# The first microseconds of a four-block transformer kernel: one wait removed, loads reordered, weight preparation handed to GpSimd

### What is the reference?

```python
def _L0_attn_ref(x, A, Wb, bb, Wc, bc, Wd, bd, Wdelta, bdelta):      # x: (32, 256, 128)
    delta = jax.nn.softplus(jnp.einsum('btc,ch->bth', x, Wdelta) + bdelta)
    A_log = -jax.nn.softplus(A)
    A_bar_log = delta * A_log
    B_bar = delta * (jnp.einsum('btc,ch->bth', x, Wb) + bb)
    A_log_cum = jnp.clip(jnp.cumsum(A_bar_log, axis=1), -20.0, 20.0)
    A_log_cum_shifted = jnp.concatenate([jnp.zeros_like(A_log_cum[:, :1, :]), A_log_cum[:, :-1, :]], axis=1)
    B_shift = B_bar * jnp.exp(-A_log_cum_shifted)
    h = jnp.exp(A_log_cum) * jnp.cumsum(B_shift, axis=1)
    return jnp.einsum('bth,hc->btc', h, Wc) + bc + jnp.einsum('btc,cd->btd', x, Wd) + bd
...
x = _layernorm(x + _L0_attn_ref(x, ...), axis=-1)   # scan block
x = _layernorm(x + _L0_ffn_ref(x, ...), axis=-1)    # r = sigmoid(xr W_r), k = relu(xk W_k)^2, r * (k W_v)
x = _layernorm(x + _L1_attn_ref(x, ...), axis=-1)   # linear attention with batch norm over all tokens
x = _layernorm(x + _L1_ffn_ref(x, ...), axis=-1)    # 32 routed experts, top 6, and a shared one
```

### Which lines change?

Five edits. GpSimd no longer waits for `rows_in` ahead of its steps, and `center_late` on VectorE, which uses those tables, goes from step 0 to step 3. The loads of `scan_cols`, `wc_rows` and `wc_tall` are issued by ScalarE on its own queue; on SyncE's, `cols` and the late `squares` go ahead of the last two parts of x. The centring of `wd`, `wst` and `wc4` goes to GpSimd, but for the three row sums, which stay on VectorE (now negated, so that the mean is added). TensorE's `y` goes ahead of `delta_pre` of part 3. The warm-up multiplies go from 4 to 6.

```diff
@@ -193,6 +193,7 @@
         th = two("tanh_half_r", (P, TT, D))
         z = [sb(f"z{k}", [P, TT, D]) for k in range(3)]
         x2k = two("x2_tok", (P, TT, D + 1))
+        wst_part = z[2][0:STK, 0, :]
         n2 = Norm2(ctx, nc)
 
 
@@ -223,7 +224,7 @@
             "gram_mm", "x2_turned", "x2_copied", "x2_kept", "gram_out"))
         raw_mm, late_ready, weights_turned = sem("raw_v_mm"), sem("late_step"), sem("weights_turned")
 
-        WARM1 = 4
+        WARM1 = 6
         DEPTH = 6
         NJ = NCH
         JW = 2 * NB * P // NJ
@@ -266,15 +267,13 @@
             half = UTOK // 2
             e.dma_start(wproj[:, :], t["wproj"]).then_inc(wproj_in, 16)
             e.dma_start(xT[:, 0:half], t["xT"][:, 0:half]).then_inc(x_in[0], 16)
-            e.dma_start(scol[:, :], t["scan_cols"]).then_inc(scol_in, 16)
             e.dma_start(m["sq"][:, 0:EARLY, :], t["squares"][:, 0:EARLY, :]).then_inc(early_in, 16)
-            e.dma_start(wst_raw[:, :], t["wc_rows"]).then_inc(wst_in, 16)
-            e.dma_start(wc4_raw[:, :], t["wc_tall"]).then_inc(wc4_in, 16)
             e.dma_start(xT[:, half:UTOK], t["xT"][:, half:UTOK]).then_inc(x_in[1], 16)
-            for u in range(1, NU):
-                e.dma_start(xT[:, u * UTOK:(u + 1) * UTOK], t["xT"][:, u * UTOK:(u + 1) * UTOK]).then_inc(x_in[u + 1], 16)
+            e.dma_start(xT[:, UTOK:2 * UTOK], t["xT"][:, UTOK:2 * UTOK]).then_inc(x_in[2], 16)
             e.dma_start(m["cols"][:, :], t["cols"]).then_inc(cols_in, 16)
             e.dma_start(m["sq"][:, EARLY:, :], t["squares"][:, EARLY:, :]).then_inc(sq_in, 16)
+            for u in range(2, NU):
+                e.dma_start(xT[:, u * UTOK:(u + 1) * UTOK], t["xT"][:, u * UTOK:(u + 1) * UTOK]).then_inc(x_in[u + 1], 16)
             e.dma_start(m["bp"][:, :], t["bp"].broadcast_to([P, P])).then_inc(rows_in, 16)
             e.dma_start(m["ebias"][:, :], t["e_bias"].broadcast_to([P, NE])).then_inc(rows_in, 16)
             e.dma_start(m["gateT"][:, :], t["gateT"]).then_inc(rows_in, 16)
@@ -435,7 +434,7 @@
             e.wait_ge(edges_set, EDGES)
             steps([
                 (3, r_pre), (("later", 5), b_pre), (("part", 0, 19), raw_v), (("part", 1, 0), b_pre),
-                (("part", 1, 19), raw_v), (("part", 3, 0), delta_pre), (("part", 2, 1), b_pre), (0, y), (3, value),
+                (("part", 1, 19), raw_v), (("part", 2, 1), b_pre), (0, y), (("part", 3, 0), delta_pre), (3, value),
                 (("part", 4, 1), delta_pre), (1, turn_x1), (("part", 0, 4), turn_weights), (2, k_pre), (6, gram),
                 (6, turn_x2)
             ])
@@ -529,7 +528,10 @@
                 e.wait_ge(x2_turned, c + 1)
                 e.activation(m["x2T"][:, c * CH:(c + 1) * CH], X1[:, :], ACT.Copy).then_inc(x2_copied, 1)
 
+            e.dma_start(scol[:, :], t["scan_cols"]).then_inc(scol_in, 16)
             e.preload_act_table_set("natural_log_exp_and_others")
+            e.dma_start(wst_raw[:, :], t["wc_rows"]).then_inc(wst_in, 16)
+            e.dma_start(wc4_raw[:, :], t["wc_tall"]).then_inc(wc4_in, 16)
             e.wait_ge(scol_in, 16)
 
             e.activation(acol[:, 0:1], scol[:, 2:3], ACT.Abs).then_inc(s_a, 1)
@@ -698,41 +700,20 @@
             e.wait_ge(a_ready, 3)
             soft_max(0)
 
-            e.wait_ge(early_in, 16)
-            e.tensor_tensor(wd_sum[:, :], sq("Wd"), sq("ident"), ALU.add).then_inc(wd_ready, 1)
+            e.wait_ge(wd_ready, 1)
+            e.tensor_reduce(mean_d[:, :], wd_sum[:, :], AX.X, ALU.add, negate=True).then_inc(wd_ready, 1)
             e.wait_ge(wst_in, 16)
-            e.tensor_reduce(mean_c[:, :], wst_raw[:, :], AX.X, ALU.add).then_inc(wst_ready, 1)
-            e.wait_ge(wd_ready, 1)
-            e.tensor_reduce(mean_d[:, :], wd_sum[:, :], AX.X, ALU.add).then_inc(wd_ready, 1)
+            e.tensor_reduce(mean_c[:, :], wst_raw[:, :], AX.X, ALU.add, negate=True).then_inc(wst_ready, 1)
+            e.wait_ge(wc4_in, 16)
+            e.tensor_reduce(mean_c4[:, :], wc4_raw[:, :], AX.X, ALU.add, negate=True).then_inc(wc4_ready, 1)
             soft_add(0)
-            e.wait_ge(wd_ready, 2)
-            e.tensor_scalar(mean_d[:, :], mean_d[:, :], 1.0 / D, None, ALU.mult).then_inc(wd_ready, 1)
             decay_sums(0)
-            e.wait_ge(wd_ready, 3)
-            e.tensor_scalar(wd[:, :], wd_sum[:, :], mean_d[:, 0:1], None, ALU.subtract).then_inc(wd_ready, 1)
             decay_b(0)
-            e.wait_ge(wc4_in, 16)
-            e.tensor_reduce(mean_c4[:, :], wc4_raw[:, :], AX.X, ALU.add).then_inc(wc4_ready, 1)
-            e.wait_ge(wst_ready, 1)
-            e.tensor_scalar(mean_c[:, :], mean_c[:, :], 1.0 / D, None, ALU.mult).then_inc(wst_ready, 1)
-            e.wait_ge(wc4_ready, 1)
-            e.tensor_scalar(mean_c4[:, :], mean_c4[:, :], 1.0 / D, None, ALU.mult).then_inc(wc4_ready, 1)
             shifted_early(0)
-            e.wait_ge(wst_ready, 2)
-            e.tensor_scalar(wst_raw[:, :], wst_raw[:, :], mean_c[:, 0:1], None, ALU.subtract).then_inc(wst_ready, 1)
             state_sums(0)
-            e.wait_ge(wc4_ready, 2)
-            e.tensor_scalar(wc4[:, :], wc4_raw[:, :], mean_c4[:, 0:1], None, ALU.subtract).then_inc(wc4_ready, 1)
-            e.wait_ge(wst_ready, 3)
-            e.tensor_copy(wst_hi[:, :], wst_raw[:, :]).then_inc(wst_ready, 1)
             state_early(0)
 
-            e.wait_ge(wst_ready, 4)
-            e.scalar_tensor_tensor(out=wst_raw[:, :], in0=wst_hi[:, :].bitcast(F32), scalar=scol[0:STK, 3:4], in1=wst_raw[:, :],
-                                   op0=ALU.mult, op1=ALU.subtract).then_inc(wst_rest, 1)
             soft_max(1)
-            e.wait_ge(wst_rest, 1)
-            e.tensor_scalar(wst[:, :], wst_raw[:, :], -1.0, None, ALU.mult).then_inc(wst_ready, 1)
             soft_add(1)
             decay_sums(1)
             decay_b(1)
@@ -744,7 +725,7 @@
             decay_sums(2)
             e.wait_ge(cols_in, 16)
             steps([
-                (("scan", 4), decay_b), (("part", 2, 3), h_low), (("part", 0, 0), center_late),
+                (("scan", 4), decay_b), (("part", 2, 3), h_low), (("part", 0, 3), center_late),
                 (("scan", 5), decay_sums), (3, square_k), (("part", 0, 6), copy_weights), (2, mix), (4, stats2),
                 (("part", 2, 0), shifted_early), (("later", 2), h_low), (("part", 2, 2), state_early),
                 (("part", 4, 2), soft_sum), (3, gate), (("part", 3, 1), soft_sum), (("job", 2), split_hi),
@@ -804,8 +785,27 @@
             n2.setup(e)
             e.wait_ge(n2.power_set, 4)
             e.wait_ge(early_in, 16)
+            e.tensor_tensor(wd_sum[:, :], sq("Wd"), sq("ident"), ALU.add).then_inc(wd_ready, 1)
+            e.wait_ge(wd_ready, 2)
+            e.tensor_scalar(mean_d[:, :], mean_d[:, :], 1.0 / D, None, ALU.mult).then_inc(wd_ready, 1)
+            e.wait_ge(wd_ready, 3)
+            e.tensor_scalar(wd[:, :], wd_sum[:, :], 1.0, mean_d[:, 0:1], ALU.mult, ALU.add).then_inc(wd_ready, 1)
+            e.wait_ge(wc4_ready, 1)
+            e.tensor_scalar(mean_c4[:, :], mean_c4[:, :], 1.0 / D, None, ALU.mult).then_inc(wc4_ready, 1)
+            e.wait_ge(wst_ready, 1)
+            e.tensor_scalar(mean_c[:, :], mean_c[:, :], 1.0 / D, None, ALU.mult).then_inc(wst_ready, 1)
+            e.wait_ge(wst_ready, 2)
+            e.tensor_scalar(wst_raw[:, :], wst_raw[:, :], 1.0, mean_c[:, 0:1], ALU.mult, ALU.add).then_inc(wst_ready, 1)
+            e.wait_ge(wc4_ready, 2)
+            e.tensor_scalar(wc4[:, :], wc4_raw[:, :], 1.0, mean_c4[:, 0:1], ALU.mult, ALU.add).then_inc(wc4_ready, 1)
+            e.wait_ge(wst_ready, 3)
+            e.tensor_copy(wst_hi[:, :], wst_raw[:, :]).then_inc(wst_ready, 1)
+            e.wait_ge(wst_ready, 4)
+            e.wait_ge(scol_in, 16)
+            e.tensor_scalar(wst_part, wst_hi[:, :].bitcast(F32), scol[0:STK, 3:4], None, ALU.mult).then_inc(wst_rest, 1)
+            e.wait_ge(wst_rest, 1)
+            e.tensor_tensor(wst[:, :], wst_raw[:, :], wst_part, ALU.subtract).then_inc(wst_ready, 1)
             e.tensor_copy(m["identb"][:, :], sq("ident")).then_inc(ident_cast, 1)
-            e.wait_ge(rows_in, 16 * 4)
             e.wait_ge(edges_set, EDGES)
             steps([
                 (6, root2), (("job", 4), split_lo), (1, root1), (2, difference), (("later", 2), state),
```

### What did one profiled run look like?

How to read it: one execution, slowest core, us unless ns; L and a number is a source line. 1 busy time by engine, 2 the same in 40 slices (tenths; PEclk the granted TensorE clock), 3 DMA queues, 4 the chain that set the end, 5 groups by cost and what they waited for, 6 DMA issues and landing times. The chain is left out here.

```text
span 238.8 us, 4195 instructions; the slowest of 8 cores (229.7 to 238.8 us)
## 1 busy us (share of the span) xinstructions
PE 199.1 (83%) x1202; PEld 153.5 (64%) x1202; DVE 191.9 (80%) x499; ACT 160.3 (67%) x459; POOL 151.1 (63%) x167
## 2 busy tenths in 40 slices
PE   6389489998679999899999769989569999959590
PEld 4146277787567997799977655868346667838260
DVE  0389479599999899989989814659947989999984
ACT  2337388487775999899986545469839876657560
POOL 6000245079899899999986514038919779497902
PEclk9659955999997999999999988999979999999978
DMA  5997811300022000310000013000000499900002
GB/s 93 266 324 239 314 54 33 95 7 0 0 64 75 3 0 11 83 42 1 3 0 0 4 26 107 0 4 0 0 0 0 107 214 208 189 1 0 0 26 64
DMA packets 8884, 15.86 MB, mean 66 GB/s; under 512 B 1722, under 2 KB 5662, under 8 KB 8126
## 3 DMA queue, kind: packets, MB, share of 16 engines
q1 hardware_dynamic: 8862, 15.59, 25.5%
HBM read 12.64 MB, written 0.59 MB: 55 GB/s over the span
## 5 line engine op out<-in xcount | busy, mean ns | idle before, releaser
L1271 POOL TENSOR_TENSOR relu_sq<-relu 128x512 f32<-128x512 f32 x22 | 26.2, 1198 | 12.8 <-ACT relu L1222 10.6
L1233 ACT ACTIVATE hid_hi<-hid 128x512 fp32r<-128x512 f32 x32 | 20.2, 630 | 14.5 <-DVE hid L1388 12.0
L1278 POOL TENSOR_TENSOR hid_lo<-hid,hid_hi 128x512 fp32r<-128x512 f32 x15 | 22.1, 1476 | 4.6 <-DVE hid L1388 2.7
L501 ACT ACTIVATE x_tok<-bank,rstd 128x128 f32<-128x128 f32 x64 | 18.2, 368 | 9.7 <-POOL rstd L776 6.7
L387 PE MATMUL bank<-squares,k_sq 128*128 128x128 f32 x128 | 18.2, 285 | 7.4 <-DVE k_sq L641 7.4
L773 POOL TENSOR_SCALAR var_eps<-square_sum 128x4 f32<-128x4 f32 x16 | 4.1, 254 | 30.9 <-DMA wqkv_rows<-in_wqkv_rows 17.5
L402 PEld LDWEIGHTS bank<-x_tok 128*128 128x128 f32 x128 | 17.0, 195 | 8.2 <-issue 6.5
L1222 ACT ACTIVATE relu<-bank 128x512 f32<-128x512 f32 x36 | 20.8, 591 | 1.5 <-PE bank L1121 1.3
L387 PEld LDWEIGHTS bank<-squares,k_sq 128*128 128x128 f32 x128 | 15.6, 192 | 8.5 <-DVE k_sq L641 8.3
L131 POOL TENSOR_TENSOR norm_rstd<-norm_var_eps,norm_power 128x4 f32<-128x4 f32 x16 | 19.7, 1234 | 2.0
L146 ACT ACTIVATE x_tok<-z,norm_rstd 128x128 f32<-128x128 f32 x56 | 17.8, 394 | 3.5 <-POOL norm_rstd L131 3.4
(11 more groups left out here) (224 smaller groups left out, 577.3 us busy)
## 6 DMA issues: line engine op xcount, KB each, us to landing
weights_wide<-combine_rows SPq DMA_DIRECT2D x8, 512.0 KB, 12.2
x_ch<-in_xT SPq DMA_DIRECT2D x3, 1024.0 KB, 13.4
h_stacked<-h_hi SPq DMA_DIRECT2D x24, 64.0 KB, 2.0
up_raw<-in_up SPq DMA_DIRECT2D x1, 1152.0 KB, 19.9
dn_raw<-in_dn SPq DMA_DIRECT2D x1, 1152.0 KB, 20.4
x_ch<-in_xT SPq DMA_DIRECT2D x2, 512.0 KB, 8.2
h_stacked<-h_lo SPq DMA_DIRECT2D x12, 64.0 KB, 2.0
expert_select_raw<-in_select SPq DMA_DIRECT2D x1, 768.0 KB, 5.4
```

What stands on the lines that cost most here:

```text
L1233: e.activation(hh[g % NR][:, :], src[:, :], ACT.Copy).then_inc(s_hh, 1)
L1271: e.tensor_tensor(h2[g % NH][:, :], r[g % NR][:, :], r[g % NR][:, :], ALU.mult).then_inc(s_h2, 1)
L1278: e.tensor_tensor(hl[g % NR][:, :], src[:, :], hh[g % NR][:, :].bitcast(F32), ALU.subtract).then_inc(s_hlp, 1)
```

### How fast was the old version?

| | |
|---|---|
| measured time, three runs | median 238.4 us (238.29 to 247.8) |
| the profiled execution, slowest core (7) | span 238.8 us |
| spans of the other cores | 229.7 to 237.8 us |
| busy over the span | TensorE 83%, VectorE 80%, ScalarE 67%, GpSimd 63% |
| mean granted clock of TensorE | 0.918 on core 7, 0.974 on core 6 (229.7 us) |
| first layer on core 7 | first var_eps of its 16 starts at 28.2 us, the last at 120.0 us |

### What happened to the run time?

Faster: a run takes 0.72% less time than it did.

The kernel with the change takes 236.61 us (median, 235.28 to 237.42) against 237.91 us before (median, 236.35 to 247.8) when both are run 21 times; the ratio is 0.9928 with a 95% interval of 0.9909 to 0.9947. The time fell by 1.3 us, where 6.9 us were forecast. A ratio leaves out executions in which the cores of one half of the chip (0 to 3 or 4 to 7) ran over 1% longer at a lower granted clock than those of the other, and those over 1.5% above the fastest of their kernel, so it can differ from the quotient of the medians.

A forecast was written before the change was run, and what follows sets the result against it. The prediction took GpSimd's 17.48 us wait for the wqkv_rows load to bound the start; -5.3, -1.5, -1.7 and +1.6 us summed to -6.9, giving 231.5 us, range 227.5 to 236.

The forecast's parts named there:

- -5.3 for the first var_eps: Start of the first normalisation on GpSimd, core 7: without the wait, var_eps can start at about 22.9 instead of 28.2 us.
- +1.6 for new waits: First chunks: loads keep their pace, and VectorE's scan work, the large weights and x's later parts lie ahead; 1.6 us lost.
- -1.5 for the weight work taken off VectorE and the order of y: Early weight work: VectorE loses ten small operations, first output block goes ahead of a projection; 1.5 us gained together.
- -1.7 for the half clock: Core 7, 30 to 40 us, clock 0.50: if the stall causes it, 3.4 us go; half likely, so 1.7 us gained.
- An earlier start is kept to the end: Core 7, 60 to 120 us: VectorE and GpSimd, busy 56.8 and 56.3 of 60 us, set the pace, so the gain stays.
- The base: Profile of core 7 before the change, from which the forecast took its sum, with the first var_eps at 28.2 us.
- The rival that the forecast named: First chunks held by reordered loads and GpSimd's small operations, half clock persists: some 3 us remain, 235.5 us; within 2%: 0.22.

The follow-up runs named there:

- run 21: Not a label but a count: the kernel with the change and the kernel before were each run 21 times; 236.61 us against 237.91 us, ratio 0.9928.

### Why was the prediction wrong?

The forecast was 231.5 us, 6.9 us faster; the kernel takes 236.6 us against 237.9 us before, 1.3 us faster. The direction was right and the size was not.

**The main cause.** GpSimd waited 17.5 us (core 7) for the late tables ahead of the first var_eps, the start of the first normalisation. The forecast priced the removal of this wait at 5.3 us, its length past the point where the data were ready, but the wait had cost the pipeline far less, because TensorE and VectorE did work in it that now stands in line. The first var_eps came 5.5 us earlier (mean of eight cores, 25.9 to 20.5 us). TensorE, which turns the normalised chunk, had been idle for only 2.2 us ahead of that turn (0.2 us after), and the turn came 2.4 us earlier. At the first product of the next block on VectorE (xk) 3.2 us of the gain were left, at the first squared product behind it (k_sq) 1.6 us, at the seventh var_eps 2.0 us and at the last one of the layer 2.0 us. Two things took it:

- TensorE's list has the second chunk's output and a projection ahead of the first chunk's turn. With the normalisation moved ahead by 2.1 us in ScalarE's list, TensorE was at work on every core right up to the turn (23.8 to 28.7 us on core 7), and the first xk came no earlier.
- The centring of the late tables, 2.2 us of VectorE that ran at the end of its own wait before, now takes 2.9 us (34.2 to 37.1 us on core 7) ahead of the first k_sq. From the first xk to the first k_sq VectorE takes 8.8 us, 7.3 us before. Put behind that k_sq, the centring let it come 1.9 us earlier, but held the second one (TensorE idle for it 2.50 us), and the last var_eps stayed at 114.1 us.

**Where the sum failed, term by term.**

- "-5.3 for the first var_eps" has the right size, 5.5 us in the mean, in part by luck: with the wait's removal alone it came 4.4 us earlier (21.5 us), and the other parts gave the rest. That the removal gains is shown: with that part alone the kernel took 235.5 us against 238.0 us beside it, ratio 0.9886.
- "+1.6 for new waits" is the term that was mis-sized: 3.9 of the 5.5 us were gone at the first k_sq. It should have been read from the idle time of TensorE and VectorE in the kernel before, 3.9 and 3.1 us on core 7 and 2.2 us each in the mean, and not from that of GpSimd.
- "-1.5 for the weight work taken off VectorE and the order of y" didn't come on top. VectorE has 1.3 us less to do, the weights are ready 2.8 us earlier (13.0 against 15.8 us, mean of the start of the last step), and the first var_eps comes 1.0 us earlier than with the wait's removal alone; but the normalisation behind it comes 0.3 us later, held in ScalarE's list by an exponential that waits for VectorE. The wait's removal alone does as well as the full change: on one chip the ratios are 0.9884 and 0.9906.
- "-1.7 for the half clock" didn't come. On the mean of eight cores the granted clock rose from 0.78 to 0.90 in 30 to 40 us and fell from 0.89 to 0.70 in 10 to 20 us; from the first to the fourth var_eps the step grew from 17.0 to 18.0 us. Nor did that lower clock take the gain: with TensorE kept at work through its waits for x the clock in 10 to 20 us was 0.90 and the last var_eps 114.6 us, against 114.0.
- "An earlier start is kept to the end" held from the seventh chunk on: from the seventh to the last var_eps the kernel before took 51.65 us, the full change 51.56 us, and every variant without added work 51.5 to 51.8 us. What failed is that the start was not 6.9 us earlier by then, but 2.0.
- The base was taken from one execution and its slowest core: its first var_eps, at 28.2 us, was 2.3 us behind the mean of the eight, and it held a half-clock stretch from 29 to 42 us, which only two of the other seven had in like length.

The rival that the forecast named (the reordered loads and GpSimd's small operations hold the first chunks, 3 us remain, 235.5 us) came near in size and not in cause: the weights and the first var_eps came earlier than with the old loads, and the half clock, which cores did still fall to, took nothing in the mean of the eight.

**What VectorE's share in it is.** With the centring left out (2.9 us of VectorE's work on core 7) the kernel took 234.7 us and the last var_eps came 1.1 us earlier; with the same work only moved, nothing. With 2.3 us of work added about 76 us into the layer, the way from the seventh to the last var_eps grew by 0.8 us (51.6 to 52.4 us). So in both places a part of VectorE's work reaches the end, a third to two fifths of it.

**What stays open.** What sets the even pace of 51.6 us from the seventh chunk on: TensorE, VectorE and GpSimd are each busy about 93 to 96% of the middle of the layer (46.6, 47.3 and 47.9 of 50 us on core 7), and only VectorE was tested there. How the parts share the gain is open too. With the wait put back and the other four parts kept, the last var_eps came at 115.3 us, 1.3 us behind the full change, and yet the mean span of a core over four executions was 232.3 us, against 232.0 us with the wait's removal alone and 233.5 us before. The four parts beside the wait were not run one by one.

### What carries over to other kernels?

The length of an idle stretch on one engine is not the price of its wait: ask what the other engines did meanwhile, list by list in their fixed order, and count only the time in which the engines that pace the next stage were idle as well. Work that a change moves out of a gap needs a new gap; behind one consumer it no longer delays that consumer, and it may delay the next one as much. Follow a gain by marks along the pipeline in all cores (first normalisation, first product, fifth, seventh and last chunk): where it shrinks tells whose list to read and to test. To see what a piece of work costs, compare the time between two marks around it and not the last mark alone, which carries every lead from before.

### What did the runs show of the hardware?

- Two operations of the moved work grew beside GpSimd. On core 7 the subtraction for Wp took 0.29 us before, beside the last 0.1 us of a 128x4 rstd at most, and 0.77 us beside GpSimd's up_lo (128x288, 35.49 to 36.28 us) after; the scaling of the means grew from 0.17 to 0.38 us beside diff (128x512, 34.49 to 35.53 us). The three sums and six other operations took 2.2 us and then 2.9 us. The view of the lines of core 7 after, columns as ns min/median/max, first and last start:

```profile
L680 DVE TENSOR_SCALAR wp_centered<-squares,late_means x1: 771/771/771, 35.6 to 35.6; 128x128 f32<-128x128 f32 x1
L680 DVE TENSOR_SCALAR bp_centered<-bp_rows,late_means x1: 273/273/273, 36.3 to 36.3; 128x128 f32<-128x128 f32 x1
```

  The Trainium skill, "SBUF — State Buffer" (section "Summary: rules for kernel authors"), says that beside GpSimd a VectorE operation in its two-port mode, or one with two SBUF inputs while GpSimd's reads SBUF, makes the second to be issued wait until the first is done. The trace agrees in kind: the operation beside up_lo ended at 36.37 us, 0.09 us after it; no row shows the mode in which it ran.
- The engines' lists set what a gain is worth. In the full change the first norm on ScalarE began 3.5 us after its var_eps on core 7 (21.22 to 24.69 us) and 2.0 us after its rstd was done (22.73 us), because an exp_neg that waited for VectorE stood ahead of it. The Trainium skill, "PSUM — Partial Sum Buffer" (section "Engine vs sequencer instructions"), has it that the queues of ScalarE, VectorE and GpSimd are strictly first in, first out; these rows agree, with a ready norm behind an exp_neg that was not.
- The granted clock fell to 0.50 (the lower of its two levels, 1.2 of 2.4 GHz) in stretches of some microseconds in every core of every profile, often at other places from core to core: on core 7 at 8 to 18 us and 29 to 42 us before, and at 10 to 16, 26 to 29 and 40 to 43 us after. The measured time is that of the slowest core: in the profiled execution after, cores 4 and 6 with a mean clock of 0.917 took 234.7 us, core 1 with 0.960 took 229.5 us. Cores 4 and 6 were at 0.50 from 12 to 25 us, and their seventh var_eps came at 64.7 us, 2.2 us behind the mean of the eight.
